# The first layer beside the edge counts: a tile's chain over two periods, and batch norm about a pilot mean

## What was changed

In the build, tile t's operations now stand at steps counted over two periods (a step of 24 or more falls into the next period, `beside`), with what is left over run after the last step (`beside_rest`). VectorE makes the normalised tile without the ReLU, and ScalarE applies the ReLU when it copies the transposed tile out of PSUM. The product with W_in is made with channels on partitions (weights of W_in stationary, the transposed tile moving), so its output needs no second transpose; its bias is one value per partition, added by ScalarE. The matmuls are issued one or two at a time at different steps.

In block 1, GpSimd multiplies the own term and adds the batch norm's shift to the residual; two batches are buffered (`xbs`, `rbs`, over memory of `onehot` and `ring`). The mean over the first batch (the pilot) is subtracted from all rows, so that the sums of the rows and of their squares are taken in one sweep; before, the squares of the deviations from the full mean took a second sweep. The last part is unrolled, and VectorE starts four stages of the next batch ahead of the tables of the present one.

```diff
+        xbs = [xb, onehot[:].rearrange("p u c -> p (u c)")[:, 0:B * D].rearrange("p (j d) -> p j d", j=B)]
+        rbs = [rb, ring[:].rearrange("p u c -> p (u c)")[:, 0:B * D].rearrange("p (j d) -> p j d", j=B)]
...
-        PS1_IN, PS2_IN = psum[:, 5, 0:D], psum[:, 6, 0:D]
+        PS1_IN, PS2_IN, PST_IN = psum[:, 5, 0:D], psum[:, 6, 0:D], psum[:, 7, 0:D]
...
-                   [("b_in", io["L0_gnn_b_in"]), ("b_hid", io["L0_gnn_b_hid"][0])]),
+                   [("b_hid", io["L0_gnn_b_hid"][0])]),
...
+        b_in = pbuf[:, D:D + Q]
...
+        def beside(stages, t, s, scale=1):
+            for at, stage in stages:
+                behind, step = divmod(at, BUILD // scale)
+                if step == s and not (isinstance(t, int) and t < behind):
+                    stage(t - behind if behind else t)
+        def beside_rest(stages, scale=1):
+            for at, stage in stages:
+                if at >= (MEETS - (T - 1) * BUILD) // scale:
+                    stage(T - 1)
...
+            def tile_out(t):
+                sp.wait_ge(*ev("in_lo", t + 2))
+                sp.dma_start(tile_rows(tables[0], t), s_tab[:, 0:1, :].bitcast(F32)).then_inc(sem("in_tab0"), 16)
+                sp.wait_ge(*ev("in_own", t + 2))
+                sp.dma_start(tile_rows(own_dram, t), s_out[:, 0:1, :]).then_inc(sem("in_own_out0"), 16)
...
-                    if s == 10 and not (isinstance(t, int) and t == T - 1):
+                    if s == 16 and not (isinstance(t, int) and t == T - 1):
                         sp.wait_ge(*ev("in_h", t + 2))
                         tile_in(t + 1)
-                    if s == 21:
-                        sp.wait_ge(*ev("in_lo", t + 2))
-                        sp.dma_start(tile_rows(tables[0], t), s_tab[:, 0:1, :].bitcast(F32)).then_inc(sem("in_tab0"), 16)
-                        sp.wait_ge(*ev("in_own", t + 2))
-                        sp.dma_start(tile_rows(own_dram, t), s_out[:, 0:1, :]).then_inc(sem("in_own_out0"), 16)
+                    if s == 21 and not (isinstance(t, int) and t == 0):
+                        tile_out(t - 1)
...
+            tile_out(T - 1)
...
-            def ga_own(k, more):
-                if more:
-                    sp.wait_ge(*ev("ga_own", k * 4 + 1))
-                    sp.dma_start(tbuf[:], rows(gat_table, k + 1)).then_inc(sem("ga_xh"), 16)
-            def ga(k, more):
+            sp.wait_ge(*ev("mm", U + STEPS))
+            for k in range(K):
+                if k > 0:
+                    sp.wait_ge(*ev("ga_prod", k))
+                sp.dma_start(tbuf[:], rows(gat_table, k)).then_inc(sem("ga_xh"), 16)
+                if k < 2:
+                    sp.dma_start(rbs[k], rows(res, k)).then_inc(sem("ga_r"), 16)
+                    sp.wait_ge(*ev("ga_r", 16 * (k + 1)))
+            for k in range(K):
                 sp.wait_ge(*ev("ga_x2", k * B + B))
-                sp.dma_start(rows(res, k), xb[:]).then_inc(sem("ga_rstored"), 16)
-                if more:
-                    sp.dma_start(rb[:], rows(res, k + 1)).then_inc(sem("ga_r"), 16)
+                sp.dma_start(rows(res, k), xbs[k % 2]).then_inc(sem("ga_rstored"), 16)
+                if k + 2 < K:
+                    sp.dma_start(rbs[k % 2], rows(res, k + 2)).then_inc(sem("ga_r"), 16)
                 sp.wait_ge(*ev("ga_lo", k * B + B))
                 sp.dma_start(rows(tables[0], k), tab_b[:].bitcast(F32)).then_inc(sem("ga_tab_out"), 16)
                 sp.wait_ge(*ev("ga_own_next", k * B + (FREE + B)))
                 sp.dma_start(rows(own_dram, k), tbuf[:, :, 0:D]).then_inc(sem("ga_own_out"), 16)
-            sp.wait_ge(*ev("mm", U + STEPS))
-            sp.dma_start(tbuf[:], rows(gat_table, 0)).then_inc(sem("ga_xh"), 16)
-            sp.dma_start(rb[:], rows(res, 0)).then_inc(sem("ga_r"), 16)
-            batches(sp, ga_own)
-            batches(sp, ga)
+                if k + 2 < K:
+                    sp.wait_ge(*ev("ga_r", 16 * (k + 3)))
...
+            pool.wait_ge(*ev("w_self", 1))
+            for k in range(K):
+                pool.wait_ge(*ev("ga_xh", 16 * (k + 1)))
+                if k >= 2:
+                    pool.wait_ge(*ev("bs_rows", k - 1))
+                nc.gpsimd.tensor_tensor(xbs[k % 2].rearrange("p j (h d) -> p j h d", h=HEADS), tbuf[:, :, 0:D].rearrange("p j (h d) -> p j h d", h=HEADS),
+                                        w_self[:, k * B:(k + 1) * B, :].unsqueeze(3).broadcast_to([P, B, HEADS, DH]), ALU.mult).then_inc(sem("ga_prod"), 1)
+            pool.wait_ge(*ev("bn_shift", 1))
+            for k in range(K):
+                pool.wait_ge(*ev("ga_r", 16 * (k + 1)))
+                for j in range(B):
+                    nc.gpsimd.tensor_tensor(rbs[k % 2][:, j, :], rbs[k % 2][:, j, :], bn_b[:], ALU.add).then_inc(sem("ga_rb"), 1)
...
-            def in_T1(t):
+            def in_T(t):
                 pe.wait_ge(*ev("in_h", t + 2))
-                pe.wait_ge(*ev("in_own", t + 1))
-                transposed(PS2_IN, s_h).then_inc(sem("in_T1"), 1)
-            def in_P1(t):
-                pe.wait_ge(*ev("in_hT1", t + 2))
-                pe.wait_ge(*ev("in_lo", t + 1))
-                product(PS1_IN, D, cols(W["in", "W_in"], D)).then_inc(sem("in_P1"), 1)
-            def in_T2(t):
-                pe.wait_ge(*ev("in_h0", t + 2))
-                transposed(PS2_IN, s_h).then_inc(sem("in_T2"), 1)
-            def in_P2(t):
-                pe.wait_ge(*ev("in_hT2", t + 2))
-                product(PS1_IN, D, cols(W["in", "agg"], D)).then_inc(sem("in_P2"), 1)
-                product(PS2_IN, D, cols(W["in", "self"], D)).then_inc(sem("in_P3"), 1)
+                pe.wait_ge(*ev("in_hT", t + 1))
+                transposed(PST_IN, s_h).then_inc(sem("in_T"), 1)
+            def in_P1(b):
+                def f(t):
+                    if b == 0:
+                        pe.wait_ge(*ev("in_hT", t + 2))
+                        pe.wait_ge(*ev("in_lo", t + 1))
+                    at = W["in", "W_in"] + b * P
+                    for q in range(Q):
+                        last = nc.tensor.matmul(PS1_IN[:, b * P:(b + 1) * P], wbuf[:, q, at:at + P], s_hT[:, q, :], start=(q == 0), stop=(q == Q - 1))
+                    if b == Q - 1:
+                        last.then_inc(sem("in_P1"), 1)
+                return f
+            def in_P2(q):
+                def f(t):
+                    if q == 0:
+                        pe.wait_ge(*ev("in_h0", t + 2))
+                    last = nc.tensor.matmul(PS1_IN, s_u[:, 0, q, :], cols(W["in", "agg"], D)(q), start=(q == 0), stop=(q == Q - 1))
+                    if q == Q - 1:
+                        last.then_inc(sem("in_P2"), 1)
+                return f
+            def in_P3(q):
+                def f(t):
+                    if q == 0:
+                        pe.wait_ge(*ev("in_own", t + 1))
+                    last = nc.tensor.matmul(PS2_IN, s_u[:, 0, q, :], cols(W["in", "self"], D)(q), start=(q == 0), stop=(q == Q - 1))
+                    if q == Q - 1:
+                        last.then_inc(sem("in_P3"), 1)
+                return f
...
+            in_stages = [(16, in_T), (25, in_P1(0)), (26, in_P1(1)), (35, in_P2(0)), (36, in_P2(1)), (37, in_P3(0)), (38, in_P3(1))]
             def build(t, steps):
-                stages = {8: in_T1, 10: in_P1, 14: in_T2, 16: in_P2}
                 for s in range(steps):
                     n, static = t * BUILD + s, isinstance(t, int)
-                    if s in stages:
-                        stages[s](t)
+                    beside(in_stages, t, s)
...
+            beside_rest(in_stages)
...
-            for bank, (name, items, at) in enumerate((("bs", 1, lambda t, j: acc[:, bass.ds(t, 1), 0:D].rearrange("p t c -> p (t c)")),
-                                                      ("bv", B, lambda t, j: hbuf[:, j, :]))):
-                def sums(k):
+            pe.wait_ge(*ev("ga_o", 4))
+            for j in range(B):
+                last = nc.tensor.matmul(psum[:, 2, 0:D], ones[:], xb[:, j, :], start=(j == 0), stop=(j == B - 1))
+            last.then_inc(sem("pilot_mm"), 1)
+            for k in range(K):
+                for bank, name in enumerate(("bs_rows", "bv_rows")):
+                    pe.wait_ge(*ev(name, k + 1))
                     for j in range(B):
-                        pe.wait_ge(*ev(name + "_rows", k * items + (j + 1 if items > 1 else 1)))
-                        first, final = (isinstance(k, int) and k == m and j == n for m, n in ((0, 0), (K - 1, B - 1)))
-                        nc.tensor.matmul(psum[:, bank, 0:D], (ones_last if final else ones)[:], at(k * B + j, j),
-                                         start=first, stop=final).then_inc(sem(name + "_mm"), 1)
-                sums(0)
-                with pe.Fori(1, K - 1) as k:
-                    sums(k)
-                sums(K - 1)
+                        t = k * B + j
```

(211 more changed lines are left out.)

## The program it belongs to

```python
edge_index = jnp.stack([src, dst])
h = jnp.maximum(_layernorm(x, axis=-1), 0.0)
x = x + _L0_gnn_ref(h, ..., edge_index)
h = jnp.maximum(_layernorm(x, axis=-1), 0.0)
x = x + _L1_gnn_ref(h, edge_index, ...)
...
# _L0_gnn_ref
h = x @ W_in + b_in
for l in range(n_layers):
    agg = jax.ops.segment_sum(h[src], dst, num_segments=n) / deg
    h = jax.nn.relu(agg @ W_agg[l] + h @ W_self[l] + b_hid[l])
return h @ W_out + b_out
...
# _L1_gnn_ref, after the attention sums
out = jax.ops.segment_sum(msg, dst, num_segments=N).reshape(N, H * D) + bias
mean = jnp.mean(out, axis=0)
var = jnp.var(out, axis=0)
out = (out - mean) * jax.lax.rsqrt(var + BN_EPS) * gamma + beta
return out + x
```

## Baseline

| what | value |
|---|---|
| time before, median of 3 (range) | 8223.91 us (8223.77 to 8232.46) |
| the profiled execution: time, span | 8216.65 us, 8214.6 us |
| whole span, busy: PE, DVE, ACT, POOL | 6601.9, 3720.7, 2459.9, 2393.6 us |
| 400 to 700 us (build of the counts), busy of 300 us: PE, DVE, ACT, POOL | 226.12, 263.62, 234.50, 56.39 us; granted clock 0.88 |
| 5000 to 5200 us (block 1's batch norm), busy of 200 us: PE, DVE, ACT, POOL | 103.67, 134.02, 45.35, 0.00 us; granted clock 0.72 |

### Profiler output for the unedited kernel

One profiled execution on the slowest core, in us unless ns is written; L12 is line 12 of the kernel. 1 busy time (PEld: TensorE's weight loads), 2 busy tenths in 40 slices (PEclk: granted clock), 3 DMA queues, 4 the chain that ended last, 5 costly groups with the idle time before them and its releaser, 6 DMA issues.

```text
span 8214.6 us, 125004 instructions
## 1 busy us (share of the span) xinstructions
PE 6601.9 (80%) x29456; PEld 4878.4 (59%) x29457; DVE 3720.7 (45%) x11036; ACT 2459.9 (30%) x6790; POOL 2393.6 (29%) x3589
## 2 busy tenths in 40 slices
PE   1777777779999999998788886499989995677676
PEld 0222232268878777776555554378878884666665
DVE  4888888801111111222677777412223333444443
ACT  0877777700000001111222221212223333222222
POOL 1111111100010001111777771000011114666664
PEclk9988889889999999998788887699999997888887
DMA  3454545587787787774333332588887762333332
GB/s 87 176 182 181 182 180 183 182 303 275 281 325 276 273 315 270 253 253 165 101 106 106 106 105 74 198 309 292 320 297 243 243 240 81 104 103 101 104 102 76
DMA packets 661160, 1591.46 MB, mean 194 GB/s; under 512 B 84104, under 2 KB 299161, under 8 KB 660826
## 3 DMA queue, kind: packets, MB, share of 16 engines
q1 hardware_dynamic: 534441, 1221.78, 41.9%
q0 software_dynamic: 126512, 366.84, 15.1%
HBM read 1199.09 MB, written 395.63 MB: 194 GB/s over the span
## 4 chain that ended last, share of the span: by engine, by line
PE 36%; issue 5%; DVEq 4%; DVE 4%; DMA 3%; ACT 1%; POOL 1%; SPq 0%; ACTq 0%; POOLq 0%
PE psum L1071 12%; PE psum L1211 6%; PE psum L1307 5%; PE psum L1277 3%; DVEq L2049 3%; PE psum L1199 2%; PE psum L1187 2%; PE psum L1289 1%; PE psum L1031 1%; PE psum L943 1%; PE psum L1040 1%; DMA g_own<-own_dram 1%; DMA slab<-adj 1%; DMA rb<-res 1%; PE psum L948 1%
## 5 line engine op out<-in xcount | busy, mean ns | idle before, releaser
L1071 PE MATMUL psum<-X,slab 128*128 128x512 f32 x12495 | 3110.9, 403 | 176.5 <-DMA slab<-adj 138.0
L1071 PEld LDWEIGHTS psum<-X,slab 128*128 128x128 f32 x12495 | 2348.1, 191 | 713.7 <-DMA slab<-adj 120.8
L2046 DVE TENSOR_TENSOR acc<-acc,psum 128x264 f32 (+1 forms) x1660 | 697.4, 420 | 667.5 <-PE psum L1307 399.3
L1151 PE MATMUL psum<-hot_j,hot_key 128*128 128x392 bf16 x2348 | 671.6, 372 | 319.2 <-ACT hot_key L1410 201.4
L1925 DVE SCALAR_TENSOR_TENSOR staged<-staged,keep_all,psum 128x392 fp32r<-128x392 f32 x1174 | 722.9, 616 | 174.3 <-PE psum L1151 174.0
L1392 ACT ACTIVATE key_sq<-iota_row,edge_key 128x128 f32<-128x128 f32 x2348 | 744.9, 390 | 2.3 <-DVE staged L1861 2.3
L794 POOL DMA_DIRECT2D table<-s_tab x147 | 80.2, 545 | 2048.1 <-DVE s_tab L1893 2048.1
L1910 DVE TENSOR_SCALAR hot_j<-iota_j,edge_col 128x392 bf16<-128x392 bf16 x2348 | 637.9, 313 | 0.0
L1893 DVE TENSOR_TENSOR s_tab<-psum,s_tab 128x256 fp32r<-128x256 f32 x196 | 82.8, 422 | 1198.1 <-ACT s_tab L1353 1198.1
L763 POOL TENSOR_TENSOR ends_fold<-fold,ends_all 128x16 fp32r<-128x16 f32 x1174 | 271.3, 231 | 1189.8 <-PE psum L1161 1164.8
L1161 PE MATMUL psum<-staged,ends_fold 128*16 128x392 f32 x1174 | 559.9, 477 | 24.7 <-DVE staged L1925 1.2
(11 more groups left out here) (351 smaller groups left out, 8348.1 us busy)
## 6 DMA issues: line engine op xcount, KB each, us to landing
slab<-adj SPq DMA_DIRECT2D x385, 1344.0 KB, 6.3
slab<-adj SPq DMA_DIRECT2D x315, 896.0 KB, 5.8
adj<-staged SPq DMA_DIRECT2D x1174, 196.0 KB, 1.9
X<-table SPq DMA_DIRECT2D x35, 1792.0 KB, 14.6
table<-s_tab POOLq DMA_DIRECT2D x147, 256.0 KB, 3.0
g_own<-own_dram POOLq DMA_DIRECT2D x35, 896.0 KB, 8.1
own_dram<-s_out POOLq DMA_DIRECT2D x147, 128.0 KB, 5.2
table<-s_tab SPq DMA_DIRECT2D x49, 256.0 KB, 2.1
```

The source lines that it names most:

```text
L1071: last = nc.tensor.matmul(sums_of(j), slab[:, c % SLABS, u, j * P:(j + 1) * P], X[:, d, :], start=(d == 0), stop=(d == KT - 1))
L1151: last = nc.tensor.matmul(psum[:, s % 4, 0:J], hot_key[:, s // 2 % 4, s % 2, h, :], hot_j[:, s % 4, h, :], start=(h == 0), stop=(h == 1))
L2046: V.tensor_tensor(a, a, psum[:, bank, 0:w], ALU.add).then_inc(sem("summed"), 1)
```

## Forecast, written ahead of the run

The prediction took VectorE as the build's fullest engine, idle behind the counting matmul, and stores and VectorE as binding block 1's later batches. 8224 - 140 (build) - 65 (batch norm) = 8019 us, stated as 8025; range 7960 to 8110 us.

## Timing with the edit

The edit saved 3.4% of the run time.

The changed kernel takes 7944.89 us (median of 8; 7937.68 to 7955.32) against 8223.52 us (median of 8; 8217.71 to 8232.46). The ratio is 0.9662, 95% interval 0.9652 to 0.9673: 279 us faster, where 199 us had been forecast and 7960 to 8110 us was the range. The profiled executions are 261 us apart (spans 8214.6 and 7953.6 us); the one of before lies at the low end of its times, the one of after at the high end.

A forecast was written before the change was run, and what follows sets the result against it.

The forecast's parts named there:

- late hand-overs in the build: Build of the counts: engines wait on each other inside one period; spreading the chain over two should save 140 us net.
- a residual load in the way: Block 1 batch norm: VectorE waits for an 11.5 us residual load; a batch ahead, 28.5 us should become about 22 us.
- a second sweep in the batch norm: Block 1, first own product to first residual: the second sweep goes, so 110 us should become 90 us.
- 3.0 us a period: Build: of VectorE's 3.5 us idle per 24-step period, 3.0 us returns in each of 49 periods, 147 us.
- The last tile's tail: End of the build: the last tile's remaining operations now follow the last step, costing some 7 us.
- The batch norm: 65 us forecast: Block 1 batch norm: shorter first part plus 45 us from seven batches, together 65 us saved.
- The slower side: Build: TensorE falls to 1.2 GHz more, period 31 us; with a 10 us GpSimd product, near 8300 us; slower 0.03.
- all other stretches unchanged: Outside the build and block 1's batch norm, everything should take what it took before.

## Review

### Why the prediction was right in direction and too small

The prediction was 8025 us, with 7960 to 8110 us as its range; 7944.89 us was measured against 8223.52 us before. Its mechanisms were right in the main (late hand-overs in the build, a residual load in the way and a second sweep in the batch norm), and two sizes were too small.

**Main cause, the build.** Of the 261 us between the two profiled executions 193 us lie in the build of the counts, 1435.4 us before and 1242.1 us after. The cause is the place of a tile's operations in the engines' orders, ScalarE's above all. ScalarE makes the one-hot rows (hot_key) without which no counting matmul starts, and it reached the tile's operations before their inputs were there. ScalarE's instructions of the kernel before in one such place (start us, us, idle before and its releaser in brackets):

```profile
917.29 0.70 ACT L1410 ACTIVATE hot_key<-key_sq,ones 128x512 bf16<-128x512 f32 x1
...
919.08 0.70 ACT L1410 ACTIVATE hot_key<-key_sq,ones 128x512 bf16<-128x512 f32 x1
921.59 0.60 ACT L1382 ACTIVATE s_h<-s_res,nmr,rstd 128x256 f32<-128x256 f32 x1 [1.81 <-DVE nmr L1883]
922.10 1.26 ACT L1392 ACTIVATE key_sq<-iota_row,edge_key 128x128 f32<-128x128 f32 x4
923.26 0.71 ACT L1410 ACTIVATE hot_key<-key_sq,ones 128x512 bf16<-128x512 f32 x1
```

A hot_key serves two steps. The one of 919.08 us came 1.8 us after the one before it, but its successor only 4.2 us later, at 923.26 us: ScalarE stood still until the shift (nmr) came from VectorE, whose own order has it seven steps into the period. VectorE in turn stood still 106.7 of the 900 us from 400 to 1300 us for the counting matmul, and that matmul 123.7 us for hot_key: the waits of the three engines form a loop.

What ScalarE's idle time was for shows that this set the pace. In the kernel before it was busy 23.1 us of the 29.35 us of a period, and all the other 6.25 us went to inputs of tile operations (2.8 for the variance, 1.9 for the shift, 0.8 and 0.7 for TensorE), none until a buffer for hot_key came free: ScalarE never ran so far ahead of TensorE that its buffers were full. In the kernel after it is the other way round, with 74.9 us in 1100 us for a free buffer and 0.9 us for a tile operation. VectorE's own work is 25.5 us when nothing holds it up. ScalarE thus had 2.4 us a period to spend on waiting; the other 3.85 us lengthened the period. With the operations of before, but spread over three periods, the period was 25.5 us, the build took 1247.2 us and the kernel 7962.68 us. ScalarE still waited 1.9 us a period for tile operations there, within what it can spend. So the place of the operations in the engines' orders is shown to be the cause (with the matmuls issued one a step, worth 14.5 us: with them in two blocks the build took 1256.6 us), and the operations saved (second transpose, bias sum, shift) are worth about 5 us once it is right. No run moved the operations of ScalarE alone, or spread those of before over two periods instead of three, so the share of each engine's order is read from the waits and not from a run. Fewer hand-overs help by themselves too: with the new operations but all in one period ScalarE waited 3.8 us a period instead of 6.25 us, and the period was 26.7 us; that kernel took 8005.72 us, and its build was 132 us shorter than before. With the distance kept, their number hardly matters.

**The step that failed: 3.0 us a period.** The prediction took VectorE's idle time, 3.5 us in each period of 24 counting steps, for all there was to win, and held back 0.5 us of it for hand-overs that would stay late. Measured were 3.9 us, from 29.35 to 25.44 us. No wait stayed (0.3 us in 1100 us), which gives back the whole 3.5 us. Another 0.3 us came from VectorE's busy time: the same instructions cost 25.9 us a period in the kernel before and 25.5 us with the old operations spread out. The single records are as long as they were (30.3 us a period, added up, in both); they overlap by 4.8 us a period instead of 4.4 us, since here an instruction that follows another without a wait starts before the other's record ends. The last 0.1 us is the operations saved. Over 49 periods this is 46 us more than forecast. The last tile's tail was put at 7 us and measured 3.6 us.

**The batch norm: 65 us forecast, 83 us measured.** This is the second term that was too small. The part up to the shift fell from 113.0 us to 85.2 us (forecast: from 110 to 90 us). The load of a batch took 5.0 us and the GpSimd product 3.3 us alone, where 4.1 us had been assumed, but 4.3 to 4.9 us beside VectorE. The seven batches then took 150.7 us up to the end of the last store, where 7 x 22 = 154 us had been forecast; the same stretch had been 205.7 us, more than the 7 x 28.5 us that the sum took off. The residual load of 11.5 us left the chain as forecast, and the stores took its place. The forecast had said that VectorE waits for the whole of that load; before, VectorE stood still for it only 24.6 us in five batches, at most 5.2 us in one. With only the build changed the kernel took 8037.01 us, so the batch norm brings 92 us of the whole by the medians.

**The slower side did not come.** The fear was that TensorE would fall to its lower clock for more of the build, and a period would take 31 us. Its granted clock in the build (400 to 1300 us) went from 0.89 to 1.00, so it ran at 2.4 GHz throughout instead of falling to 1.2 GHz at times, and the mean counting matmul went from 371 to 331 ns. Before, TensorE had waited 123.7 of these 900 us for hot_key, after 12.3 us. That these waits alone lower the clock is not shown: with the new operations in one period TensorE waited 139.5 us and its clock was 0.92. No run held the clock fixed, so what it adds to ScalarE's waits for TensorE (1.5 us a period before) is not separated.

**Left open.** The forecast held all other stretches unchanged, but 14.5 us came back between the first pass and block 1, in code that is the same: 3320.9 us before, 3335.4 us after, 3335.8 us with the old operations spread out, 3332.4 us with only the build changed, 3331.1 us with the own term's product on VectorE, but 3326.7 us with the new operations in one period and 3327.2 us with the matmuls in two blocks. Each is one execution, and no row names a place for it. The profiled executions are 261 us apart and the medians 279 us.

### What to carry to other kernels

When side work is placed in the order of an engine that feeds another, look at what the feeding engine waits for. If it never waits for a free buffer, but only for inputs of the side work, its busy time with these waits sets the period, however full another engine looks (here 708 us busy of 900, against 793 us of VectorE). It can spend on waits what the fullest engine's packed work leaves it, here 2.4 us a period; what goes beyond lengthens the period. Place each side operation so many steps after its input that the input is there, over as many periods as that takes; fewer operations help only while some still come too early. What is to be won is then the distance to the fullest engine's packed work, not its idle time alone.

### What the runs showed of the hardware

VectorE and GpSimd kept each other from running when both read two tensors of SBUF. In the kernel after, VectorE's instructions and GpSimd's in the same stretch (start us, us):

```profile
4822.24 2.02 DVE L2173 TENSOR_TENSOR xb<-xb,acc 128x1792 f32<-128x1792 f32 x1 [3.10 <-POOL xb L909]
...
4838.13 2.02 DVE L2182 TENSOR_TENSOR acc<-onehot,bn_a 128x1792 f32<-128x1792 f32 x1
4840.06 3.22 DVE L2171 TENSOR_TENSOR den<-acc,w_self 128x56 f32<-128x56 f32 x1
4843.24 2.02 DVE L2173 TENSOR_TENSOR xb<-xb,acc 128x1792 f32<-128x1792 f32 x1
```

```profile
4818.94 3.27 POOL L909 TENSOR_TENSOR xb<-tbuf,w_self 128x1792 f32<-128x1792 f32 x1 [14.34 <-DMA tbuf<-gat_table]
...
4838.35 4.86 POOL L909 TENSOR_TENSOR xb<-tbuf,w_self 128x1792 f32<-128x1792 f32 x1 [7.53 <-DVE acc L2182]
```

GpSimd's first product takes 3.27 us, with VectorE idle after the first 0.2 us. Started at 4838.35 us, inside VectorE's 2.02 us sum, it takes 4.86 us, and VectorE's next instruction, 56 columns that take 0.22 us elsewhere, lasts 3.22 us and ends with it (4843.28 and 4843.21 us). With the product moved to VectorE (2.02 us) the small sum took 0.21 us in all seven batches, a batch 8.6 us instead of 9.66 us, and the stretch up to the batch norm's shift 76.4 us instead of 85.2 us, in one execution. So the move to GpSimd cost time in this stretch, although VectorE was the fuller engine; whether it did in the whole time (7944.69 us) one execution does not show. The Trainium skill, page "SBUF — State Buffer", section "SBUF: two separate sides", states this as a port pair that both engines use under an exclusive lock, held for the whole instruction, also by a VectorE instruction with two SBUF inputs against a GpSimd one that reads SBUF. This trace agrees: GpSimd's product was 1.8 us in when VectorE's sum ended (4838.35 to 4840.15 us), and took 3.06 us more.
